# Index scores of a sparse attention: 1024-column units, zero-padded query tiles, sums on VectorE

**Profiler page.** How to read it: one execution, slowest core, us unless ns; L and a number is a source line. 1 busy time by engine, 2 the same in 40 slices (tenths; PEclk the granted TensorE clock), 3 DMA queues, 4 the chain that set the end, 5 groups by cost and what they waited for, 6 DMA issues and landing times. The chain is left out here.

```text
span 3482.0 us, 45060 instructions
## 1 busy us (share of the span) xinstructions
PE 2622.4 (75%) x12496; PEld 1651.7 (47%) x12497; DVE 2087.5 (60%) x4677; ACT 1584.9 (46%) x2875; POOL 465.3 (13%) x758
## 2 busy tenths in 40 slices
PE   5991069601689989998999999588249999997693
PEld 2330023201467767775777677455124444444452
DVE  3338953598267767775777777532317776763422
ACT  2446324660256555664655566223112666664231
POOL 0220012100011111101111110031300000000314
PEclk8555555555699999999999999789675999998797
DMA  3000000001300000000000000222270022000123
GB/s 98 0 0 0 0 0 0 0 0 39 110 10 7 7 9 9 7 6 11 7 7 7 10 7 1 73 80 78 67 172 8 2 37 37 1 1 2 61 82 100
DMA packets 82226, 100.62 MB, mean 29 GB/s; under 512 B 24931, under 2 KB 71619, under 8 KB 79043
## 3 DMA queue, kind: packets, MB, share of 16 engines
q1 hardware_dynamic: 69476, 70.45, 7.8%
q0 software_dynamic: 12544, 27.68, 2.5%
HBM read 60.99 MB, written 36.70 MB: 28 GB/s over the span
## 5 line engine op out<-in xcount | busy, mean ns | idle before, releaser
L1122 ACT ACTIVATE aa_pt_hi<-psum 128x512 fp32r<-128x512 f32 x544 | 322.3, 595 | 343.5 <-PE psum L1028 342.8
L1662 DVE TENSOR_REDUCE ab_part_max<-psum 128x1 f32<-128x512 f32 (+3 forms) x640 | 364.2, 607 | 177.4 <-PE psum L1500 172.7
L1184 DVE TENSOR_TENSOR aa_pt_lo<-psum,aa_pt_hi 128x512 fp32r<-128x512 f32 x544 | 368.1, 687 | 39.6 <-ACT aa_pt_hi L1122 38.8
L1604 ACT ACTIVATE ab_prob<-psum 128x512 f32<-128x512 f32 (+3 forms) x640 | 303.5, 537 | 165.3 <-PE psum L1529 161.9
L1171 DVE CUSTOM_DVE_ANT_0 aa_prob<-psum,bias 128x512 f32<-128x512 f32 (+2 forms) x480 | 284.1, 597 | 108.1 <-PE psum L1018 102.4
L1500 PE MATMUL psum<-ab_k_stack,ab_q_stack 49*128 49x512 f32 (+3 forms) x640 | 285.4, 489 | 26.4 <-DVE ab_part_max L1662 25.8
L973 POOL TENSOR_TENSOR aa_tmp<-aa_q_nat,rope 128x128 f32<-128x128 f32 x256 | 109.1, 458 | 1294.7 <-ACT aa_q_nat L1099 1294.7
L1016 PE MATMUL psum<-ka_hi,aa_q_hi 128*128 128x512 f32 (+3 forms) x640 | 272.9, 426 | 9.2 <-DVE aa_chunk_max L1171 8.0
L1039 PE MATMUL psum<-aa_pt_hi,c_stack 128*128 128x512 f32 x544 | 271.5, 499 | 2.6 <-DVE aa_pt_lo L1184 2.6
L1028 PE MATMUL psum<-ident,aa_prob 128*128 128x128 f32 x1600 | 264.7, 273 | 10.2 <-ACT aa_prob L1114 5.6
L504 PE MATMUL psum<-ix_bad_row,mean 128*128 128x1 f32 x4 | 1.2, 363 | 340.9 <-DVE ix_bad_row L631 340.9
(11 more groups left out here) (343 smaller groups left out, 4980.7 us busy)
## 6 DMA issues: line engine op xcount, KB each, us to landing
f_rows_in<-sent SPq DMA_DIRECT2D x80, 128.0 KB, 2.0
done<-f_rows_out POOLq DMA_DIRECT2D x80, 128.0 KB, 2.0
aa_xt<-xT_rows SPq DMA_DIRECT2D x64, 128.0 KB, 2.4
w<-in_w SPq DMA_DIRECT2D x6, 896.0 KB, 7.2
sent<-ixp_zeros SPq DMA_DIRECT2D x4, 1280.0 KB, 10.4
x<-in_hidden SPq DMA_DIRECT2D x2, 2048.0 KB, 9.1
ab_q_stack<-stash_q_hi SPq DMA_DIRECT2D x32, 128.0 KB, 9.9
ab_k_stack<-stash_k_hi SPq DMA_DIRECT2D x32, 128.0 KB, 11.2
```

The costliest lines, as they stand in the source:

```text
L1122: nc.scalar.activation(pt_hi[(TB[t] + j) % RING][:], turn_bank[(TB[t] + j) % RING], ACT.Copy).then_inc(pt_hi_done, 1)
L1184: nc.vector.tensor_tensor(pt_lo[ring][:], turn_bank[(TB[t] + j) % RING], pt_hi[ring][:].bitcast(F32), ALU.subtract).then_inc(pt_lo_done, 1)
L1604: nc.scalar.activation(prob[i % 2][h][:, 0:w], t_bank[slot % RING][:, 0:w], ACT.Exp).then_inc(t_taken, 1)
L1662: nc.vector.tensor_reduce(part_max[e % 2][:, 4 * h + t % 4, part:part + 1], s_bank[piece % 2][:, 0:w], AX.X, ALU.max).then_inc(s_used, 1)
```

**Starting point.**

| what | value |
| --- | --- |
| time, median of 3 runs | 3481.03 us (3480.75 to 3494.99) |
| the profiled execution: time, span of the core | 3483.64 us, 3482.0 us |
| busy share of the span | PE 75%, VectorE 60%, ScalarE 46%, GpSimd 13% |
| TensorE busy in the stretches 120 to 200 us and 500 to 600 us (scores of group 0, of group 1) | 80.00 of 80 us, 100.00 of 100 us |
| VectorE, ScalarE, GpSimd busy from 120 to 200 us | 30.82, 34.88, 19.54 us |
| granted TensorE clock, 85 to 90 us (projection) | 1.00 |
| granted TensorE clock, 95 to 100, 120 to 200, 500 to 600 us (scores) | 0.51, 0.50, 0.50 |
| granted TensorE clock, 1000 to 1200 us (first attention) | 1.00 |
| matmuls of L405 and of L406 on the page | 256 each |
| idle time of TensorE before L405 on the page | 5.0 us in all |
| ScalarE relu L425, 512 columns from PSUM | 597 ns |
| ScalarE sign L498, 2048 columns | 2002 ns |

**Computes.**

```python
qi = (hidden_states @ Wq_idx + bq_idx).reshape(b, s, HI, DI)
ki = (hidden_states @ Wk_idx + bk_idx).reshape(b, s, HI, DI)
dots = jax.nn.relu(jnp.einsum('bqhd,bkhd->bhqk', qi, ki))
index_scores = jnp.einsum('bhqk,h->bqk', dots, idx_w)
```

**Modification.** The second matmul of each head now takes all 128 rows: GpSimd clears `q_alone` once per group and copies the high part of each query tile into it, with zeros in the rows of the other head, and the whole of `k_lo[:, h // 2]` is the other operand. A unit is 1024 keys of one query tile. Each head has a pair of banks, filled by four matmuls, two with each query operand, and emptied by one ScalarE relu of 1024 columns. VectorE weighs and adds all four heads from SBUF. The projection runs chunk by chunk instead of head by head, and the loops are unrolled. Lines taken out of `index_scores` are left out below.

```diff
@@ -308,10 +308,10 @@
 
 
         scores = sb("scores", [P, GT, S])
-        qs = [sb(f"qs{p}", [P, HI, P], F32R) for p in range(2)]
+        q_alone = [sb(f"q_alone{p}", [P, HI, P], F32R) for p in range(2)]
 
         spare = x[:].rearrange("p t d -> p (t d)")
-        relu = spare[:, 0:2 * (HI - 1) * CH].rearrange("p (a h n) -> p a h n", a=2, h=HI - 1)
+        relu = spare.rearrange("p (h n) -> p h n", h=HI)
         masked = spare[:, 0:S]
         junk_act = spare[:, S:S + S // 2].bitcast(BF16)
         row = {name: sb(name, [P, GT]) for name in (
@@ -327,12 +327,21 @@
         unsolved = sb("unsolved", [P, 1], I32)
         top = sb("top", [P, NT])
         for g in range(NT // GT):
-            index_scores(nc, f"ixs{g}", g, xT, bank, w_q, b_q, q_stack, k_stack, k_lo, qs, relu, weight, scores, high, low)
+            index_scores(nc, f"ixs{g}", g, xT, psum, w_q, b_q, q_stack, k_stack, k_lo, q_alone, relu, weight, scores, high,
+                         low)
             index_threshold(nc, f"ixt{g}", g, bank, const, scores, kth, masked, junk_act, row, flag, aim, shift,
                             places, best, pick, bad_row, unsolved, top, bias, empty, filled)
 
 
-def index_scores(nc, tag, g, xT, bank, w_q, b_q, q_stack, k_stack, k_lo, qs, relu, weight, scores, high, low):
+def index_scores(nc, tag, g, xT, psum, w_q, b_q, q_stack, k_stack, k_lo, q_alone, relu, weight, scores, high, low):
+
+    QC = GT * P // CH
+    WIDE = 2 * CH
+    HALVES = S // WIDE
+    UNITS = GT * HALVES
+
+    def pair(h):
+        return psum[:, h * WIDE:(h + 1) * WIDE]
 
     with Phase(nc, tag) as phase:
         sem = phase.sem
@@ -340,119 +349,93 @@
         projected = sem("projected")
         high_done = sem("high_done")
         low_done = sem("low_done")
+        cleared = sem("cleared")
         staged = sem("staged")
         dotted = sem("dotted")
...
         relu_done = sem("relu_done")
         summed = sem("summed")
...
         with nc.Block() as block:
             @block.gpsimd
             def _(pool):
...
+                def stage(t):
+
+                    pool.wait_ge(high_done, HI * (t * P // CH + 1))
+                    if t >= 2:
+                        pool.wait_ge(dotted, (t - 1) * HALVES * HI)
+                    for odd in range(2):
+                        rows = high(odd)
+                        nc.gpsimd.tensor_copy(q_alone[t % 2][rows, odd::2, :],
+                                              q_stack[rows, odd::2, t * P:(t + 1) * P].bitcast(F32)).then_inc(staged, 1)
+                        pool.wait_ge(staged, 2 * t + odd + 1)
+
+                for p in range(2):
+                    for odd in range(2):
+                        nc.gpsimd.memset(q_alone[p][low(odd), odd::2, :].bitcast(F32), 0.0).then_inc(cleared, 1)
+                        pool.wait_ge(cleared, 2 * p + odd + 1)
+                for t in range(GT):
+                    stage(t)
 
             @block.tensor
             def _(pe):
...
                 for n in range(HI * QC):
...
+                    c, h = divmod(n, HI)
                     for k in range(KC):
...
+                        last = nc.tensor.matmul(pair(h)[:, c * CH:(c + 1) * CH], w_q[:, k, h, :, :].rearrange("p a d -> p (a d)"),
                                                 xT[:, k, g * GT * P + c * CH:g * GT * P + (c + 1) * CH],
                                                 start=k == 0, stop=k == KC - 1)
                     last.then_inc(projected, 1)
...
+                pe.wait_ge(cleared, 4)
+                for u in range(UNITS):
+                    t, half = divmod(u, HALVES)
+                    if half == 0:
+                        pe.wait_ge(staged, 2 * (t + 1))
+                    for h in range(HI):
+                        if u == 0:
+                            pe.wait_ge(low_done, HI * (QC - 1) + h + 1)
+                        else:
+                            pe.wait_ge(relu_done, (u - 1) * HI + h + 1)
+                        for part, (queries, keys) in enumerate(((q_stack[:, h, t * P:(t + 1) * P], k_stack[:, h, :]),
+                                                                (q_alone[t % 2][:, h, :], k_lo[:, h // 2, :]))):
+                            for c in range(2):
+                                cols = slice(half * WIDE + c * CH, half * WIDE + (c + 1) * CH)
+                                last = nc.tensor.matmul(pair(h)[:, c * CH:(c + 1) * CH], queries, keys[:, cols],
+                                                        start=part == 0, stop=part == 1)
+                        last.then_inc(dotted, 1)
 
             @block.scalar
             def _(act):
                 for n in range(HI * QC):
...
+                    c, h = divmod(n, HI)
                     act.wait_ge(projected, n + 1)
...
+                    nc.scalar.activation(q_stack[:, h, c * CH:(c + 1) * CH], pair(h)[:, c * CH:(c + 1) * CH], ACT.Identity,
                                          bias=b_q[:, h:h + 1]).then_inc(high_done, 1)
...
+                for u in range(UNITS):
+                    for h in range(HI):
+                        act.wait_ge(dotted, u * HI + h + 1)
+                        if u:
+                            act.wait_ge(summed, (u - 1) * HI + h + 1)
+                        nc.scalar.activation(relu[:, h, :], pair(h), ACT.Relu).then_inc(relu_done, 1)
 
             @block.vector
             def _(dve):
                 for n in range(HI * QC):
...
+                    c, h = divmod(n, HI)
                     rows, cols = low(h), slice(c * CH, (c + 1) * CH)
                     dve.wait_ge(high_done, n + 1)
...
+                    nc.vector.scalar_tensor_tensor(out=q_stack[rows, h, cols], in0=pair(h)[rows, c * CH:(c + 1) * CH],
                                                    scalar=b_q[rows, h:h + 1], in1=q_stack[rows, h, cols].bitcast(F32),
                                                    op0=ALU.add, op1=ALU.subtract).then_inc(low_done, 1)
...
+                for u in range(UNITS):
+                    t, half = divmod(u, HALVES)
+                    into = scores[:, t, half * WIDE:(half + 1) * WIDE]
+                    for h in range(HI):
+                        dve.wait_ge(relu_done, u * HI + h + 1)
+                        if h == 0:
+                            nc.vector.tensor_scalar(into, relu[:, h, :], weight[:, 0:1], None, ALU.mult).then_inc(summed, 1)
+                        else:
+                            dve.wait_ge(summed, u * HI + h)
+                            nc.vector.scalar_tensor_tensor(out=into, in0=relu[:, h, :], scalar=weight[:, h:h + 1], in1=into,
+                                                           op0=ALU.mult, op1=ALU.add).then_inc(summed, 1)
 
 
 def index_threshold(nc, tag, g, bank, const, scores, kth, masked, junk_act, row, flag, aim, shift, places, best, pick,
```

More of the change, by code:

```diff
@@ L172, in _, with index_mask @@
                         last.then_inc(turned, 1)
-def index_mask(nc, arg, x, xT, bank, const, bias, empty, filled, sent):
+def index_mask(nc, arg, x, xT, psum, bank, const, bias, empty, filled, sent):
     with Phase(nc, "ix") as phase:
@@ L342, in index_scores @@
         low_done = sem("low_done")
+        cleared = sem("cleared")
         staged = sem("staged")
         dotted = sem("dotted")
-        first_used = sem("first_used")
         relu_done = sem("relu_done")
         summed = sem("summed")
[L348 to L351, removed]
         with nc.Block() as block:
@@ L383, in _ @@
+                for p in range(2):
[4 more added lines that the diff above has]
+                    stage(t)
             @block.tensor
             def _(pe):
-                pe.sem_inc(dotted, NCH * HI * 2)
                 for n in range(HI * QC):
-                    h, c = divmod(n, QC)
+                    c, h = divmod(n, HI)
@@ L388, in _ @@
                     for k in range(KC):
-                        last = nc.tensor.matmul(bank[n][:], w_q[:, k, h, :, :].rearrange("p a d -> p (a d)"),
+                        last = nc.tensor.matmul(pair(h)[:, c * CH:(c + 1) * CH], w_q[:, k, h, :, :].rearrange("p a d -> p (a d)"),
                                                 xT[:, k, g * GT * P + c * CH:g * GT * P + (c + 1) * CH],
@@ L411, in _ @@
                 for n in range(HI * QC):
-                    h, c = divmod(n, QC)
+                    c, h = divmod(n, HI)
                     act.wait_ge(projected, n + 1)
-                    nc.scalar.activation(q_stack[:, h, c * CH:(c + 1) * CH], bank[n][:], ACT.Identity,
+                    nc.scalar.activation(q_stack[:, h, c * CH:(c + 1) * CH], pair(h)[:, c * CH:(c + 1) * CH], ACT.Identity,
                                          bias=b_q[:, h:h + 1]).then_inc(high_done, 1)
[L416 to L429, removed]
+                for u in range(UNITS):
[4 more added lines that the diff above has]
+                        nc.scalar.activation(relu[:, h, :], pair(h), ACT.Relu).then_inc(relu_done, 1)
             @block.vector
```

(6 more changed lines are left out.)

**Forecast.** TensorE was taken to bound the index scores, 370 us for both groups; at VectorE's pace about 156 us, so 214 us saved gives 3267 us. With 13 us for returns to half clock, 3280 us was predicted, range 3250 to 3335.

**After the run.** New time over old: 0.9385, so faster.

The changed kernel takes 3270.89 us (median of four runs, 3263.28 to 3273.85), the kernel before 3480.89 us in the same comparison: 210.0 us less, recorded ratio 0.9385 with a 95% interval of 0.9366 to 0.9405. The spans of the two profiled executions, 3482.0 and 3267.8 us, differ by 214.2 us.

A forecast was written before the change was run, and what follows sets the result against it.

The forecast's parts named there:

- TensorE bounds the index scores, and both stages lie on the path to the end: Index scores of both groups: TensorE busy throughout, 185 us a group, 370 us for both, all on the path to the end.
- Without the change of row count the loads hide, and a matmul costs 0.23 us: Score matmuls: with all 128 rows, as in the first attention, loads are hidden and starts lie 0.23 us apart at clock 1.00.
- The difference between 0.72 and 0.23 us was put down to the alternation of rows, the clock left open, with 13 us for some returns to half: Score matmuls: alternating 128 and 64 rows explains the slower starts; whether the clock holds is open, 13 us allowed.
- the 13 us: Index scores of the changed kernel: allowance of 13 us for some returns of TensorE to half clock.
- VectorE is the next limit, 4.7 us a unit: Changed scores: one multiplication and three sums on VectorE make 4.5 us a unit, with hand-overs 4.7; ScalarE's four relus 4.3 us.
- 32 units with their filling take 156 us in place of 370 us: Both groups' scores: 32 units at 4.7 us are 150 us, with filling and draining about 156, against 370 us before.
- the 214 us forecast: Index scores of both groups: 214 us saved, giving 3267 us before any allowance for the clock.
- Larger units and the new division of the work: Changed scores: 1024-column operations shared between VectorE and ScalarE, counted within VectorE's 4.7 us a unit, with no separate saving.

**Why the prediction came out right, and where one step of it failed.**

The main cause of the measured 210.0 us: the matmuls of the index scores ran at half clock in the kernel before, with every weight load exposed (it began only when the matmul ahead of it had streamed), and run at full clock with the loads hidden behind running matmuls in the changed one: 0.72 us from start to start became 0.23 us. The larger part is the clock. In the kernel before, TensorE idled 2.54 us ahead of the scores, then alternated between 128 and 64 rows; its clock fell from 1.00 to 0.50 and stayed there for the rest of the stage, in both groups. With that idle time cut to 0.93 us and no matmul of the scores changed, the kernel before took 3339.08 us in place of 3488.37 us: 149.3 us. With the alternation and the idle time put back into the changed kernel, it took 3490.07 us, all of the gain gone, and with the idle time alone put back 3276.98 us. So it takes both, the idle time and the alternation, and the change removed both.

Point by point:

- *TensorE bounds the index scores, and both stages lie on the path to the end.* Right: the searches that follow the two stages started 109.6 and 219 us earlier, and the time fell by 210.0 us.
- *Without the change of row count the loads hide, and a matmul costs 0.23 us.* Right for the scores: 0.23 us with zero rows put in, 0.42 us at the same clock with 128 and 64 rows alternating, where 0.18 us of load stands after each 0.24 us of matmul. The Trainium skill, page "TensorEngine Tiling (Array Packing)", section Tiling Modes (Key Properties), says that "Changing tiling mode (not just tile) drains the TensorE"; the trace agrees, with those 0.42 us. The page "TensorE: Matmul & The Clock Gate", Part 3, of the Trainium skill has loads overlap running matmuls only where the row groups differ, or, a few lines ahead of that, where they go to a background weight buffer. In the scores the loads were hidden at 0.23 us where every matmul took the same 128 rows, which the first of the two would not allow; there the measurement decides. Equal row counts are not the whole condition, though: the projection's matmuls all take 128 rows, of plain float32 operands, and start 0.43 us apart at full clock with every load exposed; why was not taken apart.
- *The difference between 0.72 and 0.23 us was put down to the alternation of rows, the clock left open, with 13 us for some returns to half.* This is the step that failed. At full clock the alternation makes 0.42 us of 0.23 us; the way from 0.42 to 0.72 us is the half clock, and that took the alternation and, ahead of it, idle time which the page of the kernel before already showed ahead of L405, 5.0 us in all: 2.54 and 2.51 us, once at each start of the scores. The prediction gave this idle time no part, though without it the same alternation ran at full clock. That the clock stayed high in the changed kernel was left open and not reasoned, so this much of the close figure is luck: it was granted at 1.00 in every stretch read of the changed kernel's scores while TensorE had work, so the 13 us were not spent.
- *VectorE is the next limit, 4.7 us a unit.* Right, and a little short: 4.84 us, with 794 ns for the multiplication (0.7 us forecast) and 1285 ns for a sum (1.27 us). ScalarE's relu took 1026 ns, 4.1 us for four.
- *32 units with their filling take 156 us in place of 370 us.* Both terms were short: group 0 lasted 81.93 us from its first score matmul at 88.37 us to the search at 170.30 us in the changed kernel, so some 164 us for two, and 187.45 us (92.48 to 279.93 us) in the kernel before, so some 375 us. The difference, 211 us, is close to the 214 us forecast, and the spans differ by 214.2 us. Without the 13 us for the clock the sum was 3267 us, 4 us from the measured 3270.89 us; with them it was 3280 us.
- *Larger units and the new division of the work.* The prediction took them into VectorE's pace and did not price them apart. While TensorE was the limit they brought nothing: with alternating rows at full clock the old structure took 3339.08 us and the new one 3336.5 us. With only the zero rows put in, the kernel before took 3304.97 us, and the changed kernel with idle time put back took 3276.98 us, so with hidden loads they are worth at most about 28 us: the first of the two also idled longer ahead of the scores (4.08 against 2.60 us) and ran the first few us of its scores at half clock.

**What to carry to other kernels.**

Where a long stretch of dense matmuls shows a granted clock of 0.50, look at the few microseconds before the clock fell, not only at the stretch: here 2.5 us of waiting for another engine's copy, ahead of matmuls that alternate between 128 and 64 rows, cost some 75 us. Two cures worked alone here: let the first operand be ready early so that TensorE goes from one stage to the next almost without idle time (149.3 us less), or give all matmuls the same row count, with zero rows if need be, so that their loads hide and an idle time does no lasting harm (186 us less). And where the idle column of a profile shows a small total, ask where in time it lies before it is written off as small.

**What was not expected of the hardware.**

- The clock keeps a memory. The same alternating matmuls ran a whole group at 1.00 when they began almost without idle time, and a whole group at 0.50 after 2.5 us of it. What in the alternation keeps the clock from returning stays open. Exposed loads alone don't: the projection, 128 rows in every matmul and every load exposed, came back from 0.50 to 1.00 within 5 us of its start. The half-used rows, the change of row count and the number format (the projection's operands are plain float32) were not tried apart.
- VectorE's sums and GpSimd's work slow each other. In the kernel before, each sum of 512 columns took 750 to 752 ns. There GpSimd's addition (121.31 to 122.59 us) was over before the next sums began (123.22 and 124.77 us). With only the zero rows put in, the chunks came closer together, sums and additions overlapped (an addition from 124.15 to 125.43 us, two sums from 124.81 us on), and the sums took 750 to 1483 ns, as the durations (least, median, most, in ns) of that line show:

```profile
L463 DVE SCALAR_TENSOR_TENSOR ix_scores<-x,ix_weight,ix_scores x128: 750/768/1483, 96.3 to 479.3; 128x512 f32 x128
```

  In the changed kernel the sums keep to 1283 to 1287 ns, and it is GpSimd's copies that stretch:

```profile
L367 POOL CAST ix_q_alone<-ix_q_stack x32: 391/1176/1333, 82.9 to 420.7; 64x256 fp32r<-64x256 f32 x32
```

  The Trainium skill, page "SBUF — State Buffer", section Who interferes with whom, says that a VectorE instruction with two SBUF inputs contends with a GpSimd instruction that reads SBUF; these rows agree. The zero rows are not what does it: with only the idle time taken from the kernel before, the sums took 750 to 1203 ns, median 930 ns. That GpSimd no longer adds is one possible source of what the new structure is worth, but it was not tried apart.
